# Pre-norm block of attention and feed-forward: the first turn's pieces spread over other units, VectorE's order there anew, small shifts in the loop

**Profiler page.** How to read it: one execution, slowest core, us unless ns; L and a number is a source line. 1 busy time by engine, 2 the same in 40 slices (tenths; PEclk the granted TensorE clock), 3 DMA queues, 4 the chain that set the end, 5 groups by cost and what they waited for, 6 DMA issues and landing times. The chain is left out here.

```text
span 315.9 us, 10900 instructions
## 1 busy us (share of the span) xinstructions
PE 291.0 (92%) x4278; PEld 131.9 (42%) x4278; DVE 238.3 (75%) x641; ACT 269.0 (85%) x302; POOL 50.5 (16%) x93
## 2 busy tenths in 40 slices
PE   7887969899999999999999999999998999799986
PEld 7873321243344433543354325343442324344565
DVE  4998999269968898769966996799775683544564
ACT  3527977999988999899989998999989998999911
POOL 7610120041003200050004100410022010300110
PEclk9999997999999999999999999999999999999999
DMA  7444150223305140415013230423031402200001
GB/s 189 118 130 154 42 183 13 68 70 102 102 4 170 61 143 3 120 46 178 21 58 108 100 100 0 134 78 121 0 103 62 141 0 73 67 2 2 36 2 36
DMA packets 21719, 24.80 MB, mean 79 GB/s; under 512 B 2096, under 2 KB 17712, under 8 KB 21680
## 3 DMA queue, kind: packets, MB, share of 16 engines
q1 hardware_dynamic: 21104, 23.59, 24.0%
q10 hardware_dynamic: 576, 0.69, 0.6%
HBM read 15.36 MB, written 8.65 MB: 76 GB/s over the span
## 5 line engine op out<-in xcount | busy, mean ns | idle before, releaser
L846 ACT ACTIVATE probs<-scores 128x1536 f32<-128x1536 f32 (+1 forms) x256 | 248.4, 1025 | 22.4 <-PE scores L995 17.5
L1010 PE MATMUL oacc<-probs,vaug 128*32 128x512 f32 x896 | 118.9, 603 | 3.6 <-DVE sums_t L1391 1.9
L995 PE MATMUL scores<-qst,kst 32*128 32x512 f16 x448 | 44.4, 386 | 8.0 <-ACT probs L846 6.1
L995 PEld LDWEIGHTS scores<-qst,kst 32*128 32x128 f16 x448 | 11.3, 91 | 78.7 <-ACT probs L846 73.8
L655 POOL TENSOR_SCALAR ve<-mv 128x4 f32<-128x4 f32 (+1 forms) x17 | 4.2, 246 | 215.6 <-DVE v_c L1225 131.8
L929 PE MATMUL side<-x2T_parts,gu_parts 128*32 128x512 f16 x504 | 36.0, 381 | 0.2 <-DVE x2T_parts L1481 0.2
L929 PE MATMUL side<-wqkv,xT 128*32 128x128 f32 x736 | 30.0, 278 | 1.8 <-DMA xT<-in_xT 0.9
L1010 PEld LDWEIGHTS oacc<-probs,vaug 128*32 128x32 f32 x896 | 23.5, 109 | 17.9 <-ACT probs L846 12.0
L1391 DVE STREAM_TRANSPOSE sums_t<-oacc 128x512 f32<-128x512 f32 (+1 forms) x18 | 11.8, 657 | 17.1 <-PE oacc L1010 10.0
L929 PE MATMUL side<-wdT,hT 128*32 128x128 f32 x672 | 24.2, 275 | 0.0
L929 PEld LDWEIGHTS side<-wqkv,xT 128*32 128x32 f32 x736 | 18.3, 109 | 14.1 <-issue 13.0
(11 more groups left out here) (176 smaller groups left out, 323.3 us busy)
## 6 DMA issues: line engine op xcount, KB each, us to landing
parts_dram<-parts SPq DMA_DIRECT2D x16, 256.0 KB, 2.5
qst<-parts_dram SPq DMA_DIRECT2D x15, 256.0 KB, 2.7
kst<-parts_dram SPq DMA_DIRECT2D x15, 256.0 KB, 3.0
x_res<-in_x SPq DMA_DIRECT2D x8, 256.0 KB, 3.5
parts_dram<-parts SPq DMA_DIRECT2D x16, 128.0 KB, 1.9
x_in<-in_x SPq DMA_DIRECT2D x7, 256.0 KB, 2.8
xT<-in_xT SPq DMA_DIRECT2D x7, 256.0 KB, 2.7
out_dram<-y SPq DMA_DIRECT2D x7, 256.0 KB, 2.1
```

The costliest lines, as they stand in the source:

```text
L846: act.activation(out, src, ACT.Exp).then_inc(exp_done, 1)
L995: last = pe.matmul(scores[:, j if j < TRIPLE else TRIPLE + u % 2, :], kst[r, g, kt * P:(kt + 1) * P], qst[r, g, :], start=True, stop=True)
L1010: last = pe.matmul(oacc[STRIP * j:STRIP * (j + 1), :], vaug[:, kt, NG * g + j, :], probs[:, kt, j, :], start=first, stop=last_of_half)
```

**Old kernel.**

- time, median of 3 runs: 317.02 us (317.01 to 317.66)
- the profiled execution: 317.63 us, its span 315.9 us
- mean granted clock of TensorE: 0.995
- TensorE, ScalarE, VectorE busy over the span: 291.0, 269.0, 238.3 us
- the same from 140 to 180 us (in the loop): 39.2, 38.1, 34.2 of 40 us
- VectorE from 30 to 50 us (in the first turn): 19.1 of 20 us
- gate and up products, `side<-x2T_parts,gu_parts`: 504 matmuls, 36.0 us

**Reference program.**

```python
def attn(x, ...):                       # b=8, s=512, NH=16, HD=8
    q = (x @ Wq + bq).reshape(b, s, NH, HD)      # k and v likewise
    q = layernorm(q, q_scale, q_bias)            # per head; k and v likewise
    scores = einsum('bqhd,bkhd->bhqk', q, k) * HD ** -0.5
    out = einsum('bhqk,bkhd->bqhd', softmax(scores), v).reshape(b, s, NH * HD)
    return out @ Wo + bo

def ffn(x, ...):                        # integer weights, scaled by 1/127
    h = silu(einsum('bsd,hd->bsh', x, wg)) * einsum('bsd,hd->bsh', x, wu)
    return einsum('bsh,dh->bsd', h, wd)

x = x + attn(layernorm(x))
x = x + ffn(layernorm(x))
```

**Modification.** The pieces of the first turn get other units: the values move from units 1, 3 and 4 to 2 and 3, the transposes of query and key from 5 and 6 to 6 and 7, and the query and key products of the third sequence from unit 6 to units 8, 9 and 10. VectorE's order in that turn follows. In the prologue the score bound is worked out between the statistics of the first and second sequence. In the loop some steps of the pieces change places by a unit or a side, the two parts of query and key are split in one go ahead of the second layer norm, both squares and their sums come together, and the division of the first half comes last.

```diff
@@ -86,18 +86,18 @@
 SIDE = {0: (["a_v/0"], ["a_rq"]),
         1: (["a_v/123"], []),
         2: (["a_rk"], []),
-        3: (["b_Wo/012"], []),
-        4: (["e_q/0", "b_Wo/3", "e_q/1"], []),
-        5: (["e_q/23"], []),
-        6: (["e_k/01"], ["e_k/2"]),
+        3: (["b_Wo/0"], ["b_Wo/12"]),
+        4: (["b_Wo/3", "e_q/01"], []),
+        5: (["e_q/23", "e_k/0"], []),
+        6: (["e_k/1"], ["e_k/2"]),
         7: (["b_x2T", "e_k/3"], []),
-        8: ([], ["b_g0"]),
-        9: (["b_u0"], ["b_g1"]),
-        10: (["b_g2"], []),
-        11: (["b_u1/01"], ["b_u1/2"]),
+        8: ([], ["b_g0/01", "b_u0/0", "b_g0/2", "b_u0/1"]),
+        9: (["b_u0/2"], ["b_g1"]),
+        10: ([], ["b_g2"]),
+        11: ([], ["b_u1"]),
         12: ([], ["b_u2"]),
         13: ([], ["b_d/012"]),
-        14: (["b_d/34"], ["b_d/5"]),
+        14: (["b_d/345"], []),
         15: (["b_d/6789AB"], [])}
 
 LAST_SIDE = {2: (["b_Wo"], []),
@@ -120,11 +120,13 @@
 BANK = {"a_v": 0, "a_rq": 1, "a_rk": 0, "b_Wo": 1, "e_q": 0, "e_k": 1, "b_x2T": 0, "b_g0": 0, "b_u0": 1,
         "b_g1": 0, "b_g2": 1, "b_u1": 0, "b_u2": 0, "b_d": 0}
 
-FIRST_SIDE = {1: (["a_v/0"], []),
-        3: (["a_v/12"], []),
-        4: ([], ["a_v/3"]),
-        5: ([], ["a_rq"]),
-        6: (["a_rk"], ["e_k/012", "e_q/0", "e_k/3", "e_q/123"])}
+FIRST_SIDE = {2: ([], ["a_v/01"]),
+        3: (["a_v/2"], ["a_v/3"]),
+        6: (["a_rq"], []),
+        7: (["a_rk"], []),
+        8: (["e_q/0"], ["e_q/12"]),
+        9: (["e_q/3"], ["e_k/0"]),
+        10: (["e_k/123"], [])}
 BANK.update({"f_q": BANK["e_q"], "f_k": BANK["e_k"]})
 LAST_BANK = {"b_Wo": 1, "b_x2T": 0, "b_g0": 1, "b_u0": 0, "b_g1": 1, "b_u1": 0, "b_g2": 1, "b_u2": 0, "b_d": 1,
              "z_Wo": 0, "z_x2T": 0, "z_g0": 1, "z_u0": 0, "z_g1": 1, "z_u1": 0, "z_g2": 1, "z_u2": 0, "z_d": 1}
@@ -1522,8 +1524,8 @@
 
             sums_cleared()
             ln1_stats(0)
+            score_bound()
             ln1_stats(1)
-            score_bound()
             dve.wait_ge(b_centred, 1)
             centred(0, 0)
             centred(0, 1)
@@ -1554,32 +1556,32 @@
                     later_square(1, 0)
                     later_square(1, 1)
                     sums_qk(1)
+                    fill_v(0, 1)
                     dve.wait_ge(hv_done, 2)
                     rsqrt_begin(1, RUN_OF_QK)
                     rsqrt_end(1, RUN_OF_QK)
                     heads_normed(1)
-                    fill_v(0, 1)
                     centred_v(1)
+                    affined(1, 0)
                     ln1_stats(2)
-                    affined(1, 0)
                     affined(1, 1)
                     first_part(1)
                     second_part(1)
+                    take_sums(0, 0)
+                    divide(0, 0)
                     centred(2, 0)
+                    later_square(2, 0)
+                    weights_low()
                     centred(2, 1)
-                    later_square(2, 0)
                     later_square(2, 1)
                     sums_v(1)
-                    take_sums(0, 0)
-                    divide(0, 0)
                     sums_qk(2)
                     dve.wait_ge(hv_done, 3)
                     dve.wait_ge(hv_v_done, 2)
                     rsqrt_begin(2)
                     rsqrt_end(2)
+                    fill_v(1, 0)
                     heads_normed(2)
-                    weights_low()
-                    fill_v(1, 0)
                     return
                 if early:
                     ln1_stats(i + 2)
@@ -1594,17 +1596,14 @@
                     turn_heads(i - 1)
                 if ahead:
                     affined(i + 1, 1)
+                    first_part(i + 1)
+                    second_part(i + 1)
                 if behind:
                     ln2_stats(i - 1, phase)
                 if early:
                     centred(i + 2, 0)
-                if ahead:
-                    first_part(i + 1)
                 if behind:
                     ln2_apply(i - 1)
-                if ahead:
-                    second_part(i + 1)
-                if behind:
                     copy_x2T(i - 1, phase)
                 if early:
                     centred(i + 2, 1)
@@ -1613,16 +1612,13 @@
                     sums_v(i + 1)
                 if behind:
                     silu(i - 1, 0, side[:, BANK["b_g0"], :])
-                if early:
-                    later_square(i + 2, 1)
-                if behind:
                     times_up(i - 1, 0, side[:, BANK["b_u0"], :])
                 if early:
                     later_square(i + 2, 0)
+                    later_square(i + 2, 1)
+                    sums_qk(i + 2)
                 if behind:
                     silu(i - 1, 1, side[:, BANK["b_g1"], :])
-                if early:
-                    sums_qk(i + 2)
                 if ahead:
                     if early:
                         dve.wait_ge(hv_done, i + 3)
@@ -1631,13 +1627,12 @@
                 if behind:
                     times_up(i - 1, 1, side[:, BANK["b_u1"], :])
                     silu(i - 1, 2, side[:, BANK["b_g2"], :])
-                divide(i, 0)
-                if behind:
                     times_up(i - 1, 2, side[:, BANK["b_u2"], :])
                 if ahead:
                     rsqrt_end(i + 2)
                 if early:
                     heads_normed(i + 2)
+                divide(i, 0)
                 if behind:
                     result(i - 1, phase)
                 if ahead:
```

**Effect.** Change in run time: -0.91%.

The changed kernel took 314.35 us (median of 4 runs, 313.88 to 314.55) against 317.01 us (317.00 to 317.66): 2.66 us less, a ratio of 0.9909 with a 95% interval of 0.9892 to 0.9926. Its profiled execution took 313.88 us, with a span of 312.1 us against 315.9. The two traces thus lie 3.8 us apart, more than the medians. The kernel before scatters: in a second measurement it took 318.01 us (316.69 to 319.01, 11 runs), 3.66 us above the change. So shares are read from the traces stretch by stretch, and then tried by runs.

A forecast was written before the change was run, and what follows sets the result against it. ScalarE and TensorE were taken to share the loop's bound, with ScalarE's breaks in the looser first turn moving the end. 317.0 - 3.1 (first turn) - 0.4 (prologue), loop zero, gave 313.5 us, range 312.2 to 315.6.

The forecast's parts named there:

- The first turn: ScalarE's three long breaks, together 3.91 us, go and 0.8 us stays, with sums some 0.7 us late: 3.1 us gained.
- The prologue: Score bound moved into VectorE's 1.87 us idle time frees at most 1.31 us, limited to about 0.6; 0.4 counted.
- the first query product: In the prologue, done near 9.3 us; claimed to limit the score bound's gain to about 0.6 us.
- The loop: The shifts of pieces and VectorE's operations in the loop, counted at zero, by 1 us either way.
- The way to a slower kernel that the prediction named: Unit 8's two more gate and up steps delay next scores: 3.5 us over six turns, another 0.8 from VectorE; 317.8; slower 0.07.

**Why the prediction came out near, with one step wrong and one mis-sized.**

The main cause of the 2.66 us gained is the first turn's new order. It takes 3.49 us off the way from the first exponential to the second turn (38.26 to 34.77 us), and with that part of the change alone the kernel took 313.92 us. The score bound adds 0.8 to 1.1 us, and the loop gives 1.15 us back.

The first turn was forecast to gain 3.1 us, by taking away ScalarE's breaks of 0.69, 1.86 and 1.36 us and leaving 0.8. This held, the mechanism included: the new breaks are 0.65 us and three of 0.15 to 0.19; TensorE waits 0.62 us for VectorE to take the sums where 0.7 was foreseen, and 1.90 before. Nearly all of the 0.39 us above the forecast are in the breaks: in place of the three long ones 0.65 us is left instead of 0.8, and the short ones, which the forecast left out, fell from 0.79 us in four to 0.49 in three. One of those four has a cause that was not foreseen: after the old wait of 1.90 us TensorE's granted clock was 0.66 from 48 to 50 us and 0.50, the lower of its two levels (1.2 and 2.4 GHz), from 50 to 52; 8 value matmuls took 1.77 us instead of 1.07, and ScalarE then had a break of 0.30 us where the other short ones are 0.15 to 0.19. In the trace of after the clock is 1.00 in that stretch. The moves within the first turn were tried only together.

The prologue was forecast at 0.4 us, on the ground that the first query product, "done near 9.3 us", would bound the centring. This term was mis-sized. With the score bound put back alone the kernel took 315.42 us, 1.07 above the change, and 0.76 above it in the four of six executions whose mean clock was 1.0. Centring starts 1.22 us earlier in the traces, about 1.0 of it by the score bound's place; the 1.31 us between the bound's start and centring had been named as the most. Centring does wait for that product in two of the three traces with the bound moved (0.30 and 0.40 us), so the mechanism was right. But its time, read from one trace, was not firm: the product started at 8.34 us in the trace of before, and at 7.15 to 8.04 in the five others, two of which have the bound in its old place.

The loop was forecast at zero. This step failed: it costs 0.23 us a turn, 1.15 us in five turns. The prediction allowed 1 us either way but gave no reason for the zero, and it did not look at what runs beside the operations that VectorE does earlier. The split of query and key had been moved into a wait of 2.49 us, for which its 0.68 + 1.22 us were short enough; but at that time GpSimd squares the values and sums residual and bias. Beside them the split takes 0.98 + 2.19 us, the second layer norm starts 0.66 us late, TensorE's transposes of it 0.23 us late, and ScalarE waits 0.42 instead of 0.19 us for the scores of unit 8. With the split put back alone the kernel took 313.24 us; with VectorE's order kept and GpSimd's sum moved away it took 312.97. Both have turns of 33.95 to 33.96 us, as before the change. The trace of the kernel before held a sign of it: in its first turn the same subtraction took 1.94 us, beside GpSimd's square.

The way to a slower kernel that the prediction named, two more gate and up steps ahead of unit 9's scores, is real and small: between the exponentials of units 8 and 9 the trace has 2.40 instead of 2.30 us, and between 9 and 10 it gives that back (2.34 instead of 2.43).

So the time came this near to the forecast by luck: two gains that were set too low (by 0.4 and by 0.4 to 0.7 us) met a loss of 1.15 us that was not seen. The shares add up to 3.49 + 1.07 - 1.15 = 3.41 us, or to 3.10 with 0.76 for the score bound; the first measurement has 2.66 and the second, by the kernel before in it, 3.66. The kernel before scatters by 2.3 us (316.69 to 319.01), so the sum is not closed any further. Its two longest executions of eleven, 318.76 and 319.01 us, have the lowest mean clock, 0.989; the other nine have 0.994 to 1.0 and still lie from 316.69 to 318.29 us. Where the rest of the scatter comes from was not tried.

**What to carry to other kernels.**

An idle stretch of one engine is only as long as the trace shows if what is moved there keeps its duration; before moving an operation of VectorE with two inputs in SBUF, look at what GpSimd does in the same stretch. Work of an engine that is itself idle, as GpSimd was for 25.5 us of each turn, is the cheaper thing to move. In a turn that fills its pipeline, spread side pieces so that none exceeds what a unit has to spare, and put early the operation of the helping engine (here VectorE) that frees the accumulator.

**What the runs showed of the hardware.**

VectorE's subtraction of two 128x1024 operands in SBUF takes 1.22 us alone. Beside GpSimd's sum of two operands in SBUF it took 2.19 us: it started at 166.18 us, GpSimd's sum ended at 167.29, and the subtraction ended 1.08 us after that. GpSimd's sum was longer too, 1.73 instead of 1.28 us, after a start during VectorE's cast. No wait is shown for either; the rows are just longer. The trace of the kernel before has the same in its first turn, with the square in the place of the sum:

```profile
39.63 1.51 POOL L661 TENSOR_TENSOR v_sq<-v_c 128x512 f32<-128x512 f32 x1
```

```profile
40.27 1.94 DVE L1368 TENSOR_TENSOR parts<-qk_f,parts 128x1024 f16<-128x1024 f32 x1
```

Here too the subtraction ends 1.07 us after GpSimd's operation (42.21 against 41.14).

The Trainium skill, page "SBUF — State Buffer", section "Who interferes with whom", states that a VectorE instruction with two SBUF inputs contends with a GpSimd instruction that reads SBUF, and that the one that issues second is blocked until the first is done. This case's traces agree: what is left of the subtraction after GpSimd's end is 1.08 us, nearly its whole length of 1.22, and without GpSimd's sum it is back at 1.23 us.
